# Keeping the weight preparation running for one or two more chunks, and storing the bf16 weight cache later

## The chip, the cores and the metric

One Trainium2 chip, eight NeuronCores. Every core runs the same program on its own eighth of the tokens (2048 rows of 4096) and reads its own copy of the weights and the mask. The metric is device time of the slowest of the eight cores, in microseconds (us).

## What is computed

Two matrix products of 4096 by 4096 over 16384 tokens, each between two layer norms, with a residual. Cut to what matters:

```python
def reference(x, weight1, mask, weight2, bias):
    block = mask.reshape(128, 32, 128, 32).sum((1, 3)) > 0          # 32x32 blocks
    w1 = weight1 * repeat(repeat(block, 32, 0), 32, 1)
    x = x + layernorm(einsum('bsk,nk->bsn', layernorm(x), w1))      # "layer 0"
    w2 = sign(weight2)
    x = x + layernorm(einsum('bsi,oi->bso', layernorm(x), w2) + bias)  # "layer 1"
    return x
```

Activations and weights enter as float32; the products run in bf16.

## The kernel before

**Tiling.** A core's 2048 rows are worked in 4 chunks (c = 0 to 3) of 512 rows, that is 4 row tiles of 128 (tt). A chunk runs layer 0, then layer 1. The weights of a layer come as 16 slabs (sl = 0 to 15) of 2048 by 512: slab sl covers output columns nsl = sl // 2 and input half kh = sl % 2. A slab is 64 matmuls (4 row tiles, 16 steps) into the four PSUM banks of pmm; after the second slab of a pair, VectorE copies the four banks to ARAW and takes statistics (L477 or L479, L486). The first slab of the next pair can't start before that copy.

**Where weights come from.** In chunk 0 a slab is read as float32 (4 MiB) in 8 quarters of 512 KiB through two staging buffers WST (issued on SyncE's queue, L346). VectorE multiplies each quarter with the expanded block mask BTE into the bf16 slab buffer WSL (layer 0, L375); ScalarE takes the sign (layer 1, L389). A quarter's load is issued when the conversion before the last has freed its buffer, so two loads at most are under way. There are two WSL buffers: the conversion of slab s+1 waits until the matmuls of slab s-1 are done, and the matmuls of slab s wait for its last quarter. GpSimd then stores the finished slab (2 MiB) to the cache c1m or c2m in HBM (L400). In chunks 1 to 3 a slab is one 2 MiB load from that cache (L415).

**The block mask.** For each nsl, `emit_mask_chain` has GpSimd load four 2 MiB pieces of the int32 mask into OS and XP (L230) and add neighbours (L250); then ScalarE (L264), TensorE (L274, L279) and VectorE (L288, L292) reduce and threshold, and GpSimd writes the result through HBM into BTE[nsl % 2] (L305, L314). Chains 0 and 1 come first; chain nsl = sl // 2 + 2 is emitted after the matmuls of each even slab sl up to 10.

**Order.** Each engine runs its instructions in the order in which the program emits them. For chunk 0, layer 0, VectorE has: conversion 0, conversion 1, threshold of chain 2, conversion 2, copies of pair 0, conversion 3, threshold of chain 3, conversion 4, copies of pair 1, and so on. GpSimd has: store of slab 0, store of slab 1, chain 2, store 2, store 3, chain 3, and so on.

**Between chunks.** The next chunk's x is normalized tile by tile: GpSimd loads (L511), VectorE takes statistics (L542 to L556), ScalarE normalizes (L576, L580), TensorE transposes (L204), ScalarE copies to HT (L214), and the matmuls of slab 0 for that row tile follow. Tile 0 is prepared during layer 1 of the chunk before; tiles 1 to 3 are not, since XS holds one tile. The output of the chunk before is finished by `emit_finalize` on VectorE (L710 to L736, stored from ScalarE's queue at L742, one buffer OS), emitted behind the matmuls of slab 0 and ahead of the copies of pair 0, which wait for its last instruction, as they overwrite ARAW. Between the layers `emit_a2` does the same for layer 1's input (L601 to L687).

Of the kernel before, what the change touches and what calls it, by code (L numbers as in the profile page):

```python
# [5 lines left out]
try:  # L6
# [9 lines left out]
BF16 = mybir.dt.bfloat16  # L16
# [8 lines left out]
NSL = 16  # L25
KTS = 16
NQ = 8
# [2 lines left out]
RSQ_MAGIC = 0x5F3759DF  # L30

SEMS = ["sW0", "sW1", "sWs0", "sWs1", "sX0", "sX1", "sY0", "sY1", "sM", "sM1", "sC0", "sC1",
        "sB", "sO", "sA",
        "vW", "vW2", "vMM", "vEv", "vSd", "vTr", "vTe", "vNm", "vSt", "vAs",
        "vDs", "vPs", "vMk", "vTp", "vBi", "vFi", "vXf"]

# [1 line left out]
def build():  # L38
    nc = bass.Bass("TRN2", target_bir_lowering=False)
# [10 lines left out]
    cm_d = [nc.dram_tensor("c1m", [NSL, 128, KTS * 512], BF16, kind="Internal"),  # L50
            nc.dram_tensor("c2m", [NSL, 128, KTS * 512], BF16, kind="Internal")]
    btd_d = nc.dram_tensor("btd", [128, 16], BF16, kind="Internal")

    es = contextlib.ExitStack()
    with es:
# [15 lines left out]
        BTE = [sb(f"BTE{i}", [128, 512], BF16) for i in range(2)]  # L71
# [37 lines left out]
        cachew_data = {}  # L109
        prev_ev = [None]  # L110
        bte_freed = {}
        bte_ready = {}

        def vds_edge(v, ins):
            m = inc(ins, "vDs", 1)
# [101 lines left out]
        def emit_mask_chain(nsl, first):  # L217
            halv = {}

            @blk.gpsimd  # L220
            def _(g):
                stg = [OSi32, XP[:, 0:8192].bitcast(I32)]
                ld = {}

                def issue(r):
                    rt = nsl * 4 + r
                    if rt == 0:
                        wt(g, bias_os_free)
                    sn = "sM" if rt % 2 == 0 else "sM1"
                    g.dma_start(stg[rt % 2][:, 0:4096],  # L230
                                mask_d[rt * 128:(rt + 1) * 128, :]
                                ).then_inc(sem[sn], 16)
                    cnt[sn] += 16
                    ld[r] = (sn, cnt[sn])

                issue(0)
                for r in range(4):
                    rt = nsl * 4 + r
                    if r + 1 < 4:
                        issue(r + 1)  # L240
                    wt(g, ld[r])
                    if r == 0 and nsl > 0:
                        g.wait_ge(sem["vAs"], nsl)
                    spans = [(0, 2048), (2048, 1024), (0, 512), (2048, 256),
                             (3072 + r * 128, 128)]
                    cur = stg[rt % 2][:, 0:4096]
                    for hstep in range(5):
                        dst_off, dst_n = spans[hstep]
                        a = cur.rearrange("p (a two) -> p a two", two=2)
                        ins = g.tensor_tensor(MHI[:, dst_off:dst_off + dst_n],  # L250
                                              a[:, :, 0], a[:, :, 1], op=OP.add)
                        m = inc(ins, "vPs", 1)
                        g.wait_ge(sem["vPs"], m[1])
                        cur = MHI[:, dst_off:dst_off + dst_n]
                halv[nsl] = ("vPs", cnt["vPs"])

            conv = {}

            @blk.scalar
            def _(s):  # L260
                wt(s, halv[nsl])
                if nsl >= 1:
                    s.wait_ge(sem["vTp"], 5 * (nsl - 1) + 1)
                ins = s.activation(COLRED[:, :], MHI[:, 3072:3584], AF.Identity)  # L264
                conv[nsl] = inc(ins, "vAs", 1)

            @blk.tensor
            def _(t):
                wt(t, conv[nsl])
                if first:  # L270
                    wt(t, bias_ptB_free)
                if nsl >= 1:
                    t.wait_ge(sem["vMk"], 2 * (nsl - 1) + 1)
                ins = t.matmul(ptB[0:4, 0:512], P4T[:, :], COLRED[:, :],  # L274
                               start=True, stop=True)
                inc(ins, "vTp", 1)
                t.wait_ge(sem["vMk"], 2 * nsl + 1)
                for r in range(4):
                    ins = t.transpose(ptB[:, :].bitcast(BF16)[:, 1024 + r * 4:  # L279
                                                              1028 + r * 4],  # L280
                                      BRT[0:4, r * 128:(r + 1) * 128],
                                      IDN[0:4, 0:4])
                    inc(ins, "vTp", 1)

            @blk.vector
            def _(v):
                v.wait_ge(sem["vTp"], 5 * nsl + 1)
                ins = v.tensor_scalar(BRT[0:4, :], ptB[0:4, 0:512], 0.0, None,  # L288
                                      OP.is_gt)
                inc(ins, "vMk", 1)  # L290
                v.wait_ge(sem["vTp"], 5 * nsl + 5)
                ins = v.tensor_copy(BT[:, 16 * nsl:16 * nsl + 16],  # L292
                                    ptB[:, :].bitcast(BF16)[:, 1024:1040])
                inc(ins, "vMk", 1)

            res = {}

            @blk.gpsimd
            def _(g):
                g.wait_ge(sem["vMk"], 2 * nsl + 2)  # L300
                g.wait_ge(sem["sB"], cnt["sB"])
                if nsl >= 2:
                    wt(g, bte_freed[nsl - 2])
                bteb = BTE[nsl % 2]
                g.dma_start(btd_d[:, :], BT[:, 16 * nsl:16 * nsl + 16]  # L305
                            ).then_inc(sem["sB"], 16)
                cnt["sB"] += 16
                g.wait_ge(sem["sB"], cnt["sB"])
                for a in range(4):
                    out_ap = bass.AP(bteb[:, :].tensor, 32 * a * 512,  # L310
                                     [[512, 32], [16, 32], [1, 16]])
                    in_ap = bass.AP(btd_d[:, :].tensor, a * 16,
                                    [[0, 32], [64, 32], [1, 16]])
                    g.dma_start(out_ap, in_ap).then_inc(sem["sB"], 16)  # L314
                    cnt["sB"] += 16
                res["m"] = ("sB", cnt["sB"])

            bte_ready[nsl] = res["m"]

        def emit_w_load_prep(c, layer, sl):  # L320
            su = state["slab_uses"]
            state["slab_uses"] += 1
            buf = WSL[su % 2]
            nsl, kh = sl // 2, sl % 2
            free_marks = []
            if su >= 2:
                free_marks.append(slab_done.get(su - 2))
                free_marks.append(cachew_use.get(su - 2))

            if c == 0:  # L330
                q_load = {}
                L1B = NSL * NQ

                @blk.sync
                def _(s):
                    for q in range(NQ):
# [1 line left out]
                        state["wst_uses"] += 1  # L338
                        prior = u - 2
                        if prior >= 0:  # L340
                            if prior >= L1B:
                                s.wait_ge(sem["vW2"], prior - L1B + 1)
                            else:
                                s.wait_ge(sem["vW"], prior + 1)
                        sn = "sW%d" % (u % 2)
                        s.dma_start(WST[u % 2][:, :],  # L346
                                    (w1s_d if layer == 0 else w2s_d)[
# [7 lines left out]
                if layer == 0:  # L355
                    @blk.vector
                    def _(v):
                        for q in range(NQ):
                            wt(v, q_load[q])
                            if q == 0:  # L360
                                wt(v, bte_ready[nsl])
                                for fm in free_marks:
                                    wt(v, fm)
                            j0 = q * KTQ
# [11 lines left out]
                            inc(ins, "vW", 1)  # L376
                        res["m"] = ("vW", cnt["vW"])
                        if kh == 1:
                            bte_freed[nsl] = ("vW", cnt["vW"])
                else:  # L380
                    @blk.scalar
                    def _(s):
# [10 lines left out]

                ready = res["m"]

                @blk.gpsimd
                def _(g):
                    wt(g, ready)
                    sn = "sC%d" % (su % 2)
                    g.dma_start(cm_d[layer][sl, :, :], buf[:, :]  # L400
                                ).then_inc(sem[sn], 16)
                    cnt[sn] += 16
                    cachew_use[su] = (sn, cnt[sn])
                    cachew_data[(layer, sl)] = (sn, cnt[sn])
            else:
                res = {}

# [1 line left out]
                def _(s):  # L409
                    for fm in free_marks:  # L410
                        wt(s, fm)
                    if c == 1:
                        wt(s, cachew_data[(layer, sl)])
                    sn = "sWs%d" % (su % 2)
                    s.dma_start(buf[:, :], cm_d[layer][sl, :, :]  # L415
# [331 lines left out]

        for c in range(NCH):
            t0 = c * TC
            if c == 0:  # L750
# [4 lines left out]
            else:  # L755
                emit_p0_part1(c, [1, 2, 3])
            p0_norm = emit_p0_part2(c)
            a2_norm = None

            for layer in range(2):  # L760
# [17 lines left out]
                def ht_mark(tt, _tb=tr_base):  # L778
                    return ("vTe", _tb + 2 * tt + 2)

                pend = emit_w_load_prep(c, layer, 0)
                for sl in range(NSL):
                    if sl + 1 < NSL:
                        nxt = emit_w_load_prep(c, layer, sl + 1)
# [65 lines left out]
```

## Time and profile before

| | us |
|---|---|
| median of the timed runs (2) | 3403.54 |
| lowest and highest | 3399.4, 3407.68 |
| the profiled execution | 3429.71 |
| its span on the slowest core (core 0) | 3428.3 |
| spans of all cores | 3365.8 to 3428.3 |

The profiled execution is read on core 0. "Span" is from its first to its last instruction. A granted clock of 1.00 in the profile is TensorE at 2.4 GHz, 0.50 is 1.2 GHz, and a value between is a stretch with both. TensorE is busy for 59% of the span, VectorE for 26%, ScalarE for 15%, GpSimd for 10%. Chunk 0 takes the time up to about 1499 us; chunks 1 to 3 share the rest.

### The profile page before, as it was taken

The numbers are of one execution on the slowest core, as the hardware profiler recorded it, in microseconds if no ns is written. First come the engines' busy times: TensorE is split into PE (matmuls) and PEld (weight loads), VectorE is DVE, ScalarE is ACT, GpSimd is POOL, SyncE is SP. The second block draws the span as 40 slices with busy tenths as digits, with TensorE's granted clock in tenths as the row PEclk, the third lists the DMA queues.
The fourth block names the chain that finished last, engine by engine and source line by source line (L and its number), as shares of the span: only waits on it lengthen the run. The fifth ranks groups of instructions, "written<-read, shape, count | busy, mean of one in ns | idle before, by whom it ended". The sixth has DMA issues, their size and how long they took to land.

```text
span 3428.3 us, 23912 instructions; the slowest of 8 cores (3365.8 to 3428.3 us)
## 1 busy us (share of the span) xinstructions
PE 2033.4 (59%) x9091; PEld 939.1 (27%) x9272; DVE 892.0 (26%) x1412; ACT 519.4 (15%) x340; POOL 340.5 (10%) x328
## 2 busy tenths in 40 slices
PE   1023113332624565564993897499489849947992
PEld 0011001110211222232442443244244424423440
DVE  0132112221440011124114122511412252142114
ACT  0120000000054333330005101100420020032000
POOL 4404432244000000000000000000000000000000
PEclk9986666665866777777996999699789969977896
DMA  3465566655725777754443344544335453341332
GB/s 123 135 200 187 191 212 222 189 183 184 247 108 174 239 241 238 220 201 172 158 161 123 123 172 148 189 138 155 130 123 172 158 186 147 147 147 74 123 147 98
DMA packets 72944, 573.12 MB, mean 167 GB/s; under 512 B 8800, under 2 KB 8816, under 8 KB 42112
## 3 DMA queue, kind: packets, MB, share of 16 engines
q1 hardware_dynamic: 51840, 343.96, 30.9%
q0 software_dynamic: 18688, 194.08, 16.1%
q10 hardware_dynamic: 2304, 33.56, 2.4%
q8 instruction: 75, 1.23, 0.1%
q14 instruction: 37, 0.30, 0.0%
HBM read 470.86 MB, written 100.70 MB: 167 GB/s over the span
## 4 chain that ended last, share of the span: by engine, by line
PE 39%; DMA 27%; DVE 12%; ACT 10%; POOL 7%; issue 5%; DVEq 0%; POOLq 0%; ACTq 0%; SPq 0%
PE pmm L456 37%; DMA WST<-w2s 10%; DMA WST<-w1s 8%; POOL MHI L250 6%; DMA OS<-mask 4%; DMA out<-OS 3%; DVE WSL L375 2%; DVE OS L736 2%; ACT WSL L389 2%; DMA XS<-x 2%; ACT HS L687 2%; ACT HS L656 2%; DVE BNST L542 1%; ACT HT L214 1%; DVE OS L733 1%
## 5 line engine op out<-in xcount | busy, mean ns | idle before, releaser
L456 PE MATMUL pmm<-WSL,HT 128*128 128x512 bf16 x8011 | 1903.9, 399 | 453.1 <-ACT WSL L389 196.0
L456 PEld LDWEIGHTS pmm<-WSL,HT 128*128 128x128 bf16 x8192 | 831.1, 102 | 1516.5 <-issue 699.7
L479 DVE TENSOR_TENSOR ARAW<-pmm,BIASF 128x512 bf16<-128x512 f32 x128 | 88.3, 692 | 928.8 <-PE pmm L456 928.8
L274 PE MATMUL ptB<-COLRED,P4T 128*4 128x512 bf16 x8 | 4.7, 585 | 498.7 <-ACT COLRED L264 498.7
L204 PE MATMUL ptA<-IDN,HS 128*128 128x128 bf16 x576 | 64.7, 302 | 351.5 <-ACT HS L687 238.5
L477 DVE CAST ARAW<-pmm 128x512 bf16<-128x512 f32 x128 | 85.7, 689 | 486.9 <-PE pmm L456 486.4
L375 DVE TENSOR_TENSOR WSL<-WST,BTE 128x1024 bf16<-128x1024 f32 x128 | 155.6, 1224 | 210.4 <-DMA WST<-w1s 209.4
L389 ACT ACTIVATE WSL<-WST 128x1024 bf16<-128x1024 f32 x128 | 134.9, 1056 | 254.6 <-DMA WST<-w2s 254.4
L656 ACT ACT_TABLE_LOAD x16 | 20.5, 1283 | 927.6 <-DVE XP L649 927.4
L486 DVE BATCH_NORM_STATS2 BNST<-ARAW 128x6 f32<-128x512 bf16 x256 | 158.3, 681 | 6.6
L204 PEld LDWEIGHTS ptA<-IDN,HS 128*128 128x128 bf16 x576 | 56.6, 140 | 364.8 <-issue 364.0
L274 PEld LDWEIGHTS ptB<-COLRED,P4T 128*4 128x4 bf16 x8 | 0.6, 80 | 503.1 <-issue 503.1
L250 POOL TENSOR_TENSOR MHI<-MHI 128x1024 int32<-128x1024 int32 (+3 forms) x128 | 126.1, 985 | 18.3
L264 ACT ACT_TABLE_LOAD x8 | 10.3, 1283 | 744.8 <-POOL MHI L250 744.8
L624 POOL DMA_DIRECT2D XS<-x x32 | 19.4, 605 | 1016.7 <-DVE XP L649 949.4
L288 DVE TENSOR_SCALAR BRT<-ptB 4x512 bf16<-4x512 f32 x8 | 5.4, 679 | 432.9 <-PE ptB L274 432.9
L542 DVE BATCH_NORM_STATS2 BNST<-XS 128x6 f32<-128x512 f32 x128 | 78.4, 679 | 143.3 <-DMA XS<-x 143.3
L214 ACT ACTIVATE HT<-ptA 128x2048 bf16<-128x2048 bf16 x36 | 67.6, 1877 | 275.1 <-PE ptA L204 275.1
L511 POOL DMA_DIRECT2D XS<-x x24 | 12.7, 531 | 613.6 <-ACT HS L576 563.9
L736 DVE TENSOR_TENSOR OS<-OS,ARAW 128x4096 f32<-128x4096 f32 x16 | 70.8, 4425 | 1.7
L250 POOL TENSOR_TENSOR MHI<-OS 128x2048 int32<-128x2048 int32 x16 | 57.6, 3599 | 108.4 <-DMA OS<-mask 108.3
L687 ACT ACTIVATE HS<-XP,AUX,RS 128x4096 bf16<-128x4096 bf16 x16 | 60.8, 3800 | 0.2
(56 smaller groups left out, 727.3 us busy)
## 6 DMA issues: line engine op xcount, KB each, us to landing
WSL<-c1m SPq DMA_DIRECT2D x48, 2048.0 KB, 9.5
WSL<-c2m SPq DMA_DIRECT2D x48, 2048.0 KB, 9.6
WST<-w1s SPq DMA_DIRECT2D x128, 512.0 KB, 4.8
WST<-w2s SPq DMA_DIRECT2D x128, 512.0 KB, 4.6
XS<-x POOLq DMA_DIRECT2D x56, 1024.0 KB, 6.1
OS<-mask POOLq DMA_DIRECT2D x16, 2048.0 KB, 10.4
XP<-mask POOLq DMA_DIRECT2D x16, 2048.0 KB, 12.6
c1m<-WSL POOLq DMA_DIRECT2D x16, 2048.0 KB, 9.6
```

Of the source, the lines that this page charges most:

```text
L204: ins = t.transpose(pt[:, j * 128:(j + 1) * 128], HS[:, ktg * 128:(ktg + 1) * 128], IDN[:, :])
L214: ins = eng.activation(dst, src, AF.Identity)
L250: ins = g.tensor_tensor(MHI[:, dst_off:dst_off + dst_n], a[:, :, 0], a[:, :, 1], op=OP.add)
L375: ins = v.tensor_tensor(dst, src, mk, op=OP.mult)
L389: ins = s.activation(buf[:, j0 * 512:(j0 + KTQ) * 512], WST[(wfirst + q) % 2][:, :], AF.Sign)
L456: ins = t.matmul(acc_bank(use8, nsl, tt), st_ap, mv_ap, start=(kh == 0 and j == 0), stop=(kh == 1 and j == KTS - 1))
L479: ins = v.tensor_tensor(dst, acc_bank(use8, nsl, tt), BIASF[:, nsl * 512:(nsl + 1) * 512], op=OP.add)
L486: ins = v.bn_stats(BNST[:, sslot * 48 + nsl * 6: sslot * 48 + (nsl + 1) * 6], ARAW[:, tt * D + nsl * 512: tt * D + (nsl + 1) * 512])
L542: ins = v.bn_stats(bn[:, (hf * 4 + q) * 6: (hf * 4 + q + 1) * 6], xb[:, q * 512:(q + 1) * 512])
L656: ins = s.activation(HS[:, :], XP[:, tt * D:(tt + 1) * D], AF.Square, accum_out=XSQ[:, tt:tt + 1])
L687: ins = s.activation(HS[:, :], XP[:, tt * D:(tt + 1) * D], AF.Identity, bias=AUX[:, 8 + tt:8 + tt + 1], scale=RS[:, 8 + tt:8 + tt + 1])
L736: ins = v.tensor_tensor(OS[:, :], OS[:, :], srcr, op=OP.add)
```

## The change

1. A slab goes on being read as float32 and converted in later chunks. `wr` is the chunk in which it is stored to the cache, and every chunk c up to wr converts it; only from wr + 1 on is it read from the cache. Layer 0: wr = 1 for slabs 0 to 5, 2 for slabs 6 to 15. Layer 1: wr = 0 for slabs 0 to 2, 1 for slabs 3 to 8, 2 for slabs 9 to 15. So 16 + 10 slabs of layer 0 and 13 + 7 of layer 1 are converted anew in chunks 1 and 2. Each slab is still stored once.
2. The expanded mask BTE of each nsl is stored to a new HBM tensor btea (128 KiB) by GpSimd in chunk 0, with a wait for the loads of BTE ahead of it, and is read back from SyncE's queue in the later chunks ahead of a pair's first slab.
3. For c >= 1, slabs 0 and 1 of layer 0 are emitted ahead of the statistics of x tiles 1 to 3, and slabs 2 and 3 behind them, ahead of slab 0's matmuls and `emit_finalize`. The conversions of slabs 2 and 3 wait for the matmuls of slabs 0 and 1 of the same chunk.

```diff
+                g.wait_ge(sem["sB"], cnt["sB"])
+                g.wait_ge(sem["sBw"], cnt["sBw"])
+                g.dma_start(btea_d[nsl, :, :], bteb[:, :]).then_inc(sem["sBw"], 16)
...
-        def emit_w_load_prep(c, layer, sl):
+        def emit_w_load_prep(c, layer, sl, slab_free=None):
...
-                free_marks.append(slab_done.get(su - 2))
+                free_marks.append(slab_free or slab_done.get(su - 2))
...
-            if c == 0:
+            if layer == 1:
+                wr = 0 if sl < 3 else (1 if sl < 9 else 2)
+            else:
+                wr = 1 if sl < 6 else 2
+
+            if c <= wr:
...
+                if layer == 0 and c >= 1 and kh == 0:
+                    @blk.sync
+                    def _(s):
+                        wt(s, bte_freed_p[nsl % 2])
+                        s.wait_ge(sem["sBw"], 16 * 8)
+                        sn = "sE%d" % (nsl % 2)
+                        s.dma_start(BTE[nsl % 2][:, :], btea_d[nsl, :, :]
+                                    ).then_inc(sem[sn], 16)
...
-                @blk.gpsimd
-                def _(g):
-                    wt(g, ready)
-                    ...
-                    g.dma_start(cm_d[layer][sl, :, :], buf[:, :]
+                if c == wr:
+                    @blk.gpsimd
+                    def _(g):
+                        wt(g, ready)
+                        ...
+                        g.dma_start(cm_d[layer][sl, :, :], buf[:, :]
...
             else:
+                vSd0, vMM0 = cnt["vSd"], cnt["vMM"]
+                def fwd_done(sl_prev):
+                    ...
+                pre_w.append(emit_w_load_prep(c, 0, 0))
+                pre_w.append(emit_w_load_prep(c, 0, 1))
                 emit_p0_part1(c, [1, 2, 3])
+                for sl2 in (2, 3):
+                    pre_w.append(emit_w_load_prep(c, 0, sl2,
+                                                  slab_free=fwd_done(sl2 - 2)))
```

## Rows read from the trace of the kernel before

**Rows 1.** Stretches of 50 us, core 0: busy time of each engine, clock, DMA.
```profile
core 0: us, PE busy (x) PEld busy (x) DVE busy (x) ACT busy (x) POOL busy (x), PEclk, DMA share, GB/s
...
750.00:800.00 50.00, 16.70 (x63) 6.85 (x64) 15.50 (x17) 0.00 (x0) 4.37 (x5) 0.64 0.80 266
...
1650.00:1700.00 50.00, 49.74 (x228) 22.67 (x232) 10.48 (x16) 0.00 (x0) 0.00 (x0) 1.00 0.42 142
```

**Rows 2.** Timeline of VectorE, chunk 0, layer 0: start, duration, idle before.
```profile
245.94 1.23 DVE L375 TENSOR_TENSOR WSL<-WST,BTE 128x1024 bf16<-128x1024 f32 x1 [2.08 <-DMA WST<-w1s]
...
303.64 0.17 DVE L292 COPY BT<-ptB 128x16 bf16<-128x16 bf16 x1 [0.51 <-PE ptB L279]
...
836.93 0.17 DVE L292 COPY BT<-ptB 128x16 bf16<-128x16 bf16 x1 [0.51 <-PE ptB L279]
...
857.09 1.22 DVE L375 TENSOR_TENSOR WSL<-WST,BTE 128x1024 bf16<-128x1024 f32 x1 [1.59 <-DMA WST<-w1s]
...
863.20 2.35 DVE L375 TENSOR_TENSOR WSL<-WST,BTE 128x1024 bf16<-128x1024 f32 x2
...
935.35 1.23 DVE L375 TENSOR_TENSOR WSL<-WST,BTE 128x1024 bf16<-128x1024 f32 x1 [1.06 <-DMA WST<-w1s]
```

**Rows 3.** Timeline of GpSimd, the same stage, one mask chain and what surrounds it.
```profile
461.98 0.56 POOL L400 DMA_DIRECT2D c1m<-WSL  x1 [27.64 <-DVE WSL L375]
...
503.96 3.60 POOL L250 TENSOR_TENSOR MHI<-XP 128x2048 int32<-128x2048 int32 x1 [0.20 <-POOL MHI L250]
507.70 4.37 POOL L250 TENSOR_TENSOR MHI<-MHI 128x1024 int32<-128x1024 int32 x4
517.11 0.57 POOL L305 DMA_DIRECT2D btd<-BT  x1 [5.04 <-DVE BT L292]
519.38 3.15 POOL L314 DMA_DIRECT2D BTE<-btd  x4 [1.71 <-DMA btd<-BT]
```

**Rows 4.** DMA issues of the whole span: KB each, median us to landing.
```profile
BTE<-btd POOLq DMA_DIRECT2D x32, 32.0 KB, 4.7
```

**Rows 5.** Timeline of ScalarE, chunk 0, layer 1: first and last of 128 conversions, two between.
```profile
1046.73 2.00 ACT L389 ACTIVATE WSL<-WST 128x1024 bf16<-128x1024 f32 x2
...
1354.93 1.06 ACT L389 ACTIVATE WSL<-WST 128x1024 bf16<-128x1024 f32 x1 [2.71 <-DMA WST<-w2s]
...
1365.29 1.06 ACT L389 ACTIVATE WSL<-WST 128x1024 bf16<-128x1024 f32 x1 [1.28 <-DMA WST<-w2s]
...
1480.70 1.06 ACT L389 ACTIVATE WSL<-WST 128x1024 bf16<-128x1024 f32 x1 [1.42 <-DMA WST<-w2s]
```

**Rows 6.** The staging tile WST in 1060 to 1500 us: landing of its loads.
```profile
DMA to landing us min/median/max: 3.4/4.6/12.5
```

**Rows 7.** Timeline of TensorE, chunk 0, layer 1, the matmuls of one slab.
```profile
1145.77 3.57 PE L456 MATMUL pmm<-WSL,HT 128*128 128x512 bf16 x8 [10.79 <-ACT WSL L389]
1149.56 12.23 PE L456 MATMUL pmm<-WSL,HT 128*128 128x512 bf16 x54 [0.22 <-issue]
```

**Rows 8.** Timelines at the start of chunk 1: VectorE, then GpSimd, ScalarE and TensorE.
```profile
1498.92 0.69 DVE L479 TENSOR_TENSOR ARAW<-pmm,BIASF 128x512 bf16<-128x512 f32 x1 [2.76 <-PE pmm L456]
...
1544.98 1.06 DVE L710 BATCH_NORM_AGGREGATE MV<-BNST 128x2 f32<-128x48 f32 x4
...
1605.30 4.43 DVE L736 TENSOR_TENSOR OS<-OS,ARAW 128x4096 f32<-128x4096 f32 x1
...
1514.55 0.53 POOL L511 DMA_DIRECT2D XS<-x  x1 [1.45 <-ACT HS L580]
...
1535.63 1.87 ACT L214 ACTIVATE HT<-ptB 128x2048 bf16<-128x2048 bf16 x1
...
1553.18 1.87 ACT L214 ACTIVATE HT<-ptB 128x2048 bf16<-128x2048 bf16 x1
...
1610.73 49.55 PE L456 MATMUL pmm<-WSL,HT 128*128 128x512 bf16 x217 [36.32 <-DVE ARAW L477]
```

More of the change, by code:

```diff
@@ L32 @@
 SEMS = ["sW0", "sW1", "sWs0", "sWs1", "sX0", "sX1", "sY0", "sY1", "sM", "sM1", "sC0", "sC1",
-        "sB", "sO", "sA",
+        "sB", "sO", "sA", "sE0", "sE1", "sBw",
         "vW", "vW2", "vMM", "vEv", "vSd", "vTr", "vTe", "vNm", "vSt", "vAs",
@@ L52, in build @@
     btd_d = nc.dram_tensor("btd", [128, 16], BF16, kind="Internal")
+    btea_d = nc.dram_tensor("btea", [8, 128, 512], BF16, kind="Internal")
     es = contextlib.ExitStack()
@@ L111, in build @@
         bte_freed = {}
+        bte_freed_p = {}
         bte_ready = {}
+        btea_w = {}
+        wst_sched = []
         def vds_edge(v, ins):
@@ L302, in _ @@
                 if nsl >= 2:
-                    wt(g, bte_freed[nsl - 2])
+                    wt(g, bte_freed[(0, nsl - 2)])
+                    wt(g, btea_w[nsl - 2])
                 bteb = BTE[nsl % 2]
@@ L316, in _ @@
                 res["m"] = ("sB", cnt["sB"])
-            bte_ready[nsl] = res["m"]
-        def emit_w_load_prep(c, layer, sl):
+                g.wait_ge(sem["sB"], cnt["sB"])
+                g.wait_ge(sem["sBw"], cnt["sBw"])
+                g.dma_start(btea_d[nsl, :, :], bteb[:, :]).then_inc(sem["sBw"], 16)
+                cnt["sBw"] += 16
+                btea_w[nsl] = ("sBw", cnt["sBw"])
+            bte_ready[(0, nsl)] = res["m"]
+        def emit_w_load_prep(c, layer, sl, slab_free=None):
             su = state["slab_uses"]
@@ L326, in emit_w_load_prep @@
             if su >= 2:
-                free_marks.append(slab_done.get(su - 2))
+                free_marks.append(slab_free or slab_done.get(su - 2))
                 free_marks.append(cachew_use.get(su - 2))
-            if c == 0:
-                q_load = {}
-                L1B = NSL * NQ
+            if layer == 1:
[3 more added lines that the diff above has]
+            if c <= wr:
+                q_load = {}
+                eng_sem = "vW" if layer == 0 else "vW2"
+                base = cnt[eng_sem]
+                for q in range(NQ):
+                    wst_sched.append((eng_sem, base + q + 1))
+                if layer == 0 and c >= 1 and kh == 0:
[6 more added lines that the diff above has]
+                                    ).then_inc(sem[sn], 16)
+                        cnt[sn] += 16
+                        bte_ready[(c, nsl)] = (sn, cnt[sn])
                 @blk.sync
@@ L340, in _ @@
                         if prior >= 0:
[L341 to L344, printed above, removed]
+                            ps, pv = wst_sched[prior]
+                            s.wait_ge(sem[ps], pv)
                         sn = "sW%d" % (u % 2)
@@ L360, in _ @@
                             if q == 0:
-                                wt(v, bte_ready[nsl])
+                                wt(v, bte_ready[(c, nsl)])
                                 for fm in free_marks:
@@ L378, in _ @@
                         if kh == 1:
-                            bte_freed[nsl] = ("vW", cnt["vW"])
+                            bte_freed[(c, nsl)] = ("vW", cnt["vW"])
+                            bte_freed_p[nsl % 2] = ("vW", cnt["vW"])
                 else:
@@ L394, in emit_w_load_prep @@
                 ready = res["m"]
-                @blk.gpsimd
-                def _(g):
-                    wt(g, ready)
-                    sn = "sC%d" % (su % 2)
-                    g.dma_start(cm_d[layer][sl, :, :], buf[:, :]
[L401 to L404, printed above, removed]
+                if c == wr:
+                    @blk.gpsimd
+                    def _(g):
+                        wt(g, ready)
+                        sn = "sC%d" % (su % 2)
+                        g.dma_start(cm_d[layer][sl, :, :], buf[:, :]
+                                    ).then_inc(sem[sn], 16)
+                        cnt[sn] += 16
+                        cachew_use[su] = (sn, cnt[sn])
+                        cachew_data[(layer, sl)] = (sn, cnt[sn])
             else:
@@ L411, in _ @@
                         wt(s, fm)
-                    if c == 1:
+                    if c == wr + 1:
                         wt(s, cachew_data[(layer, sl)])
@@ L749, in build @@
             t0 = c * TC
+            pre_w = []
             if c == 0:
@@ L755, in build @@
             else:
+                vSd0, vMM0 = cnt["vSd"], cnt["vMM"]
+                def fwd_done(sl_prev):
+                    if sl_prev < 0:
+                        return None
+                    if sl_prev % 2 == 0:
+                        return ("vSd", vSd0 + sl_prev // 2 + 1)
+                    return ("vMM", vMM0 + 4 * (sl_prev // 2 + 1))
+                pre_w.append(emit_w_load_prep(c, 0, 0))
+                pre_w.append(emit_w_load_prep(c, 0, 1))
                 emit_p0_part1(c, [1, 2, 3])
+                for sl2 in (2, 3):
+                    pre_w.append(emit_w_load_prep(c, 0, sl2,
+                                                  slab_free=fwd_done(sl2 - 2)))
             p0_norm = emit_p0_part2(c)
@@ L779, in ht_mark @@
                     return ("vTe", _tb + 2 * tt + 2)
-                pend = emit_w_load_prep(c, layer, 0)
+                if layer == 0 and pre_w:
+                    pend = pre_w[0]
+                    stash = pre_w[1:]
+                else:
+                    pend = emit_w_load_prep(c, layer, 0)
+                    stash = []
                 for sl in range(NSL):
                     if sl + 1 < NSL:
-                        nxt = emit_w_load_prep(c, layer, sl + 1)
+                        nxt = (stash[sl] if sl < len(stash)
+                               else emit_w_load_prep(c, layer, sl + 1))
                     ready, su = pend
```

## Prediction

> **What bounds the kernel now.** I read the spans of the cores first, then the table of 50 us stretches, and then the timelines of single engines where the table changes its pattern. Three patterns come out of it.
>
> In chunks 1 to 3 TensorE sets the pace wherever x is ready: its clock is full and 232 weight loads fit in 50 us, so a slab of 64 takes 50 x 64 / 232 = 13.8 us [rows 1]. A cached slab needs one 2 MiB load in that time, and nothing waits for it. So in these chunks there is no weight stall to remove.
>
> In chunk 0, layer 1, the conversion sets the pace. From the first to the last of 128 conversions it takes 1480.7 + 1.1 - 1046.7 = 435 us, 27.2 us a slab [rows 5], while the matmuls of a slab take 16.0 us [rows 7]. Two loads at most are under way, each lands after 4.6 us in the median [rows 6], and ScalarE needs 1.06 us more to free the buffer. Between two stores to the cache the conversions follow at (1365.29 - 1354.93) / 4 = 2.59 us [rows 5]; eight of them and the part of the table load that a slab shows give 21.6 us. A store to the cache gets in the way of the loads: (435 - 21.6) / 15 = 27.5 us for a slab behind a store, 5.9 us more.
>
> In chunk 0, layer 0, two things alternate that could overlap. VectorE converts a pair of slabs, GpSimd stands at the store of the second (27.6 us idle), and only then can it start the next mask chain; VectorE, whose next instruction is the threshold of that chain, is idle until the chain ends [rows 2, 3]. For the first pair that is from 247.2 to 303.6 us; then a pair comes every (836.93 - 303.64) / 5 = 106.7 us [rows 2], some 51 of it conversion and 55 chain.
>
> **The change part by part.** The sum is made against the profiled execution (3430 us, span 3428 us), which stands 0.8% above the median of the timed runs, 3404.
>
> *Chunk 0, layer 0: no stores.* GpSimd no longer stands at L400, so the chain runs beside the conversions. Chain 2 is then long done when VectorE reaches its threshold: the first wait shrinks from 56 us to about 1, a gain of 55. Of the chains behind it the floor is GpSimd's own round. From the end of the last store to the reduced mask it takes 512.1 - 462.5 = 49.6 us; to the copy to BT 4.2 more (it waits 5.04 us up to 517.1); then 5.4 us to the end of the BTE issues; and then the added wait, which stands until the four loads have landed (4.7 us, rows 4) and another 0.6 us to issue the store of btea [rows 3, 4]. That is 65 us. VectorE's own round is about 47 (next part but one). The DMA has to carry 8.4 MB of mask and 8.4 MB of weights in it: at 266 GB/s, the highest rate of any 50 us stretch of this stage, 63 us [rows 1]. With three bounds this close none is reached quite; I take 72. The lower end is 65. The upper end is a round in which the transfers run at 200 GB/s, about what a staging ring moves by itself (1.05 MB in 2 x 2.59 us, rows 5), with the other's traffic in its place: 84. Five rounds: 5 x (106.7 - 72) = 173 gained (113 to 208). The last four slabs, now 99 us with stores [rows 2], take about 93. Together 55 + 173 + 6 = 234.
>
> *The overlap on one memory port.* No row shows a GpSimd reduction and a conversion by L375 at the same time. GpSimd computes 3.60 + 4.37 = 8.0 us per mask piece, 32 us per chain [rows 3]; a pair's sixteen conversions are 19.6 us [rows 2]. If they could not overlap at all, ten or eleven conversions would fall into the chain and lengthen it by 13 us: 78 us a round, 30 us less gained. That is the second rival. The Trainium skill, "SBUF — State Buffer", on the shared port pair, says just this: a VectorE instruction with two SBUF inputs and a GpSimd instruction that reads SBUF take turns, the loser being blocked for the whole instruction. Both instructions here are of that kind. By the rule it would be 78 a round rather than 72; no row of before shows whether it holds.
>
> *Chunk 0, layer 1: 3 stores instead of 16.* Twelve slabs no longer follow a store: 12 x 5.9 = 71 gained.
>
> *A converted slab where a cached one was.* In layer 1 it costs 21.6 - 13.8 = 7.8 us, and 27.5 - 13.8 = 13.7 behind a store. In layer 0 VectorE also does the copies of a pair, and they stand between two conversions: 863.2 - 858.3 = 4.9 us [rows 2]. Two quarters are loaded meanwhile, so that I take 3.4 of it as lost: 46.6 for a pair without stores. With stores the four slabs of rows 2 show about 26.2 a slab, since the pause lies partly in the store's. Ends for the pace: a ring whose loads all land in the minimum of 3.4 us takes (3.4 + 1.06 + 0.6) / 2 x 8 = 20.2 us a slab [rows 6]; the slowest stretch without a store in rows 2 (837.2 to 858.3, first two quarters in hand) takes about 23.
>
> *Chunk 1, layer 0, its start.* Call the end of chunk 0's matmuls T = 1499 [rows 8]. VectorE now converts slabs 0 and 1 first: two quarters are in hand, a store comes between, T + 48. GpSimd has the stores of both slabs ahead of the x loads of tile 1, so these start at T + 48 too, behind a 2 MiB store: 5 us. Now an x load's issue to the end of its tile's copy to HT takes 1537.5 - 1514.6 = 23 us and the next tile follows after 17.6 [rows 8]: T + 76, 94, 111. The matmuls of slab 0 end at T + 117. Only then may conversion 2 start (21), and conversion 3 behind it: T + 160. The finish of the chunk before is behind both on VectorE. It now takes 1609.7 - 1545.0 = 65 us [rows 8], mostly because each tile waits for its own store from OS; the copies of pair 0 wait for it, and slab 2 for the copies: T + 227. Now slab 2 starts at 1610.7, T + 112 [rows 8]. So this start costs 115. Moving slabs 0 to 3 forward hides nothing in return, because the loads were hidden before. If the x loads are not delayed and the finish goes faster, it is 80.
>
> *Chunk 1, layer 0, the rest.* From slab 2: now 14 x 13.8 = 193. After: 14 for slab 2, then six pairs, 6 x 46.6 + 12 for two stores - 5 = 287, then 15 for the last matmuls: 316. Costs 123.
>
> *Chunk 1, layer 1.* Two cached slabs' matmuls 27.6, conversion 3 in 21.6, six behind a store 165, six more 130, last matmuls 14: 358 against 221. Costs 137.
>
> *Chunk 2.* Layer 0 from the end of slab 4: 21.6 + 9 x 26.2 + 15 = 272 against 11 x 13.8 = 152, 120. Layer 1 from the end of slab 7: 21.6 + 6 x 27.5 + 14 = 201 against 110, 90. Chunk 3 has nothing to convert and stays. So does chunk 2's start: its slabs 0 to 3 are cached, and SyncE issued those as early before. The read of BTE from btea is 128 KiB ahead of each second slab, issued while the pair before is at work: nothing, and some 3 us each if it were not covered.
>
> **Sum:** -234 - 71 + 115 + 123 + 137 + 120 + 90 = +280, or 3710 us for the profiled execution; less the 0.8%, 3682 us.
>
> **The rivals.**
>
> *Port or traffic keep more of the mask rounds (78 to 88 us each).* For it: the two engines have never run these together. Against it: three bounds lie at 47 to 65. Time: 3682 + 5 x 6 to 16 = 3712 to 3762.
>
> *The mask chain still doesn't overlap.* The threshold sits in VectorE's order behind a conversion, and the added waits make GpSimd stand for BTE. If something there still holds each chain until the pair is converted, only 61 of 234 is gained: 3682 + 173 = 3855. Against it: no wait that remains names a conversion later than two pairs back.
>
> *Cold matmuls.* With gaps between slabs TensorE's clock is at 0.50 after each gap. In chunk 0, layer 1, the first 8 matmuls take 3.57 us and the next 54 go at nearly full speed [rows 7], so 16.0 us stays under 21.6. If the clock stayed at the lower level, a slab would take 27.3 us and some 31 slabs without a store would cost 5.7 us more: 3682 + 177 = 3859.
>
> *Faster: the staged slabs keep up with the matmuls.* If, without the stores, a quarter followed every 13.8 / 8 = 1.73 us, all terms of converted slabs fall away, chunk 0, layer 1, falls to 16 x 13.8 = 221 (214 gained), and 234 + 214 - 115 = 333 is gained: about 3080. It decides below 2.0 us a quarter: the 46 slabs and the 16 of chunk 0, layer 1, have 496 quarters, and 280 / 496 = 0.56 us off each makes losses and gains equal. Against it: the smallest landing, 3.4 us, alone gives 1.7 with no conversion at all, and 2.5 with it [rows 6].
>
> **How the numbers follow.** The forecast gets 0.62, more mask rounds lost 0.20, no overlap 0.06, cold matmuls 0.05, faster 0.03; 0.04 is for what I have not seen, one quarter of it small enough to be no change or a gain. Range: the ring's lower end (20.2 a slab) takes some 85 off, the mask round at 65 another 35, the start at 80 another 35, not all at once: 3575. Upwards the rounds at 84 add 60 and the slower pace 40 to 60: 3800. Two per cent, 68 us, is about what a measurement of this kernel can tell from no change; slower by more than that 0.94, within it 0.03, faster 0.03.
>
> **What would show it.** Right: thresholds L288 some 72 us apart from the third on, with GpSimd at work in the conversions; conversions in layer 1 of chunk 0 at 2.6 us with three 2 MiB stores left; chunk 1 to 3's TensorE idle released by VectorE's and ScalarE's conversions, about 22 us a slab; in chunk 1 a gap ahead of slab 2 that ends with `emit_finalize` some 115 us later than now; chunk 3 unchanged. Wrong: a quarter's pace near 1.9 us, or landings that fall clearly below 3.4 us; a mask round near 107.

## The result

The changed kernel takes 3768.1 us in the median (11 runs), the kernel before 3415.0 (10 runs). The ratio is 1.104, 95% interval 1.101 to 1.107: the change costs about 353 us. The prediction was 3682 us, range 3575 to 3800.

In two of the 11 runs (3856 and 3861 us) and in the profiled execution one die ran at a lower clock, so the ratio is taken from the other nine runs, and the rows of the changed kernel below are those of core 2 (span 3765.9 us), on the undisturbed die.

First the groups of the changed kernel that the change bears on, by line, with mean ns of one and the idle time before them:

```profile
L485 PE MATMUL pmm<-WSL,HT 128*128 128x512 bf16 x8192 | 1977.5, 407 | 935.9 <-DVE ARAW L506 375.8 <-ACT WSL L417 356.2 <-DVE WSL L402 148.6
L402 DVE TENSOR_TENSOR WSL<-WST,BTE 128x1024 bf16<-128x1024 f32 x336 | 474.3, 1421 | 595.8 <-DMA WST<-w1s 555.7 <-PE pmm L485 39.0
L417 ACT ACTIVATE WSL<-WST 128x1024 bf16<-128x1024 f32 x288 | 303.5, 1056 | 498.6 <-DMA WST<-w2s 497.8
L254 POOL TENSOR_TENSOR MHI<-MHI 128x1024 int32<-128x1024 int32 (+3 forms) x128 | 159.2, 1244 | 18.4
```

There are 336 and 288 conversions where there were 128 and 128, and both engines wait for staging loads before most of them (253 waits for 336 conversions, 274 for 288). Two means tell more than the counts: a conversion by VectorE takes 1421 ns in the mean and took 1.22 us [rows 2], and GpSimd's small adds take 1244 ns where the same group of the kernel before has 985:

```profile
L250 POOL TENSOR_TENSOR MHI<-MHI 128x1024 int32<-128x1024 int32 (+3 forms) x128 | 126.1, 985 | 18.3
```

The spans of the stages, cut at the same instructions in both traces: the first of `emit_a2` (L601 before, L630 after), the first of `emit_finalize`, the last copy of chunk 0, and the first matmul of slab 2:

| stage | before, core 0 | after, core 2 | difference | predicted |
|---|---|---|---|---|
| up to the end of chunk 0, layer 0 | 956.6 | 742.8 | -213.9 | -234 |
| chunk 0, layer 1 | 542.3 | 483.7 | -58.6 | -71 |
| chunk 1's start, to slab 2 | 111.8 | 232.1 | +120.3 | +115 |
| rest of chunk 1, layer 0 | 198.7 | 323.8 | +125.1 | +123 |
| chunk 1, layer 1 | 348.0 | 500.3 | +152.3 | +137 |
| chunk 2's start | 66.5 | 66.5 | 0 | 0 |
| chunk 2, layer 0 | 199.7 | 327.7 | +128.0 | +120 |
| chunk 2, layer 1 | 348.5 | 453.4 | +104.9 | +90 |
| chunk 3 and the end | 656.2 | 635.6 | -20.6 | 0 |
| sum | 3428.3 | 3765.9 | +337.6 | +280 |

Chunk 3 has nothing of the change in it. Its gain of 21 us comes from core 0's clock in the trace of before, which stood at 0.81 to 0.84 for some 150 us of layer 1, 189 matmuls in 50 us against 233 in the same stage of the changed kernel; on six other cores of before this stage takes 629 to 636 us, as it does here. The first row is of before, the second of the changed kernel (columns as in [rows 1]):

```profile
3200.00:3250.00 50.00, 49.74 (x189) 20.71 (x191) 9.10 (x14) 0.00 (x0) 0.00 (x0) 0.81 0.34 126
```

```profile
3550.00:3600.00 50.00, 50.00 (x233) 22.70 (x232) 9.79 (x15) 0.00 (x0) 0.00 (x0) 1.00 0.39 147
```

Without chunk 3 the stages give +358, close to the 353 of the medians. The medians of each stage over all eight cores give nearly the same: -210, -55, +120, +128, +145, 0, +131, +97, and +4 for chunk 3.

**The mask rounds.** The copy of each reduced mask on VectorE in the changed kernel, the third and the last of eight; they answer to 303.64 and 836.93 in [rows 2]:

```profile
261.97 0.17 DVE L296 COPY BT<-ptB 128x16 bf16<-128x16 bf16 x1 [0.51 <-PE ptB L283]
...
625.83 0.17 DVE L296 COPY BT<-ptB 128x16 bf16<-128x16 bf16 x1 [0.51 <-PE ptB L283]
```

A round is (625.83 - 261.97) / 5 = 72.8 us, was 106.7, and was forecast at 72. One round on GpSimd, where [rows 3] had 49.6 us of chain behind a store:

```profile
423.44 0.56 POOL L234 DMA_DIRECT2D OS<-mask  x1
...
459.03 5.97 POOL L254 TENSOR_TENSOR MHI<-MHI 128x1024 int32<-128x1024 int32 x4
465.21 4.64 POOL L254 TENSOR_TENSOR MHI<-XP 128x2048 int32<-128x2048 int32 x1 [0.20 <-POOL MHI L254]
469.99 6.96 POOL L254 TENSOR_TENSOR MHI<-MHI 128x1024 int32<-128x1024 int32 x4
482.35 0.57 POOL L310 DMA_DIRECT2D btd<-BT  x1 [5.40 <-DVE BT L296]
...
493.87 0.58 POOL L324 DMA_DIRECT2D btea<-BTE  x1 [6.07 <-DMA BTE<-btd]
```

and VectorE in the same time:

```profile
455.41 7.41 DVE L402 TENSOR_TENSOR WSL<-WST,BTE 128x1024 bf16<-128x1024 f32 x2 [3.45 <-DMA WST<-w1s]
```

The chain now runs inside the conversions. Its four small adds take 6.0 to 7.0 us and not 4.37, and two conversions take 7.4 us and not 2.4. Of the conversions in 415 to 482 us the quickest takes 1.22 us and the slowest 4.57 (times in ns, min/median/max):

```profile
L402 DVE TENSOR_TENSOR WSL<-WST,BTE x15: 1224/1259/4574, 414.6 to 481.7; 128x1024 bf16<-128x1024 f32 x15
```

The added wait is there too, 6.1 us ahead of the store of btea.

**The pace of a converted slab.** ScalarE in the changed kernel: the first quarters of two slabs ten apart, chunk 0, layer 1, without stores; then of two slabs six apart in chunk 1, layer 1, each behind a store. They answer to [rows 5].

```profile
962.18 1.06 ACT L417 ACTIVATE WSL<-WST 128x1024 bf16<-128x1024 f32 x1
...
1189.86 1.06 ACT L417 ACTIVATE WSL<-WST 128x1024 bf16<-128x1024 f32 x1
...
1916.66 1.06 ACT L417 ACTIVATE WSL<-WST 128x1024 bf16<-128x1024 f32 x1
...
2088.22 1.06 ACT L417 ACTIVATE WSL<-WST 128x1024 bf16<-128x1024 f32 x1
```

That is 227.7 / 10 = 22.8 us and 171.6 / 6 = 28.6 us a slab, where 21.6 and 27.5 were forecast. Over the eight cores of the same execution the first is 22.3 to 22.8 us, the second 27.1 to 28.6. The end of one slab and the start of the next:

```profile
980.39 1.06 ACT L417 ACTIVATE WSL<-WST 128x1024 bf16<-128x1024 f32 x1 [2.01 <-DMA WST<-w2s]
983.14 1.28 ACT L417 ACT_TABLE_LOAD   x1 [1.69 <-DMA WST<-w2s]
984.43 1.06 ACT L417 ACTIVATE WSL<-WST 128x1024 bf16<-128x1024 f32 x1
```

Within those ten slabs a quarter follows the one before after 2.66 us in the mean, and the first quarter of a slab, with the table load ahead of it, after 4.16.

**Chunk 1's start.** T, the end of chunk 0's matmuls, is 1226.5, the start of VectorE's last copy. Behind it GpSimd's load of x tile 1 behind the second store, VectorE's finish, TensorE's slab 2; they answer to [rows 8]:

```profile
1226.48 0.69 DVE L508 TENSOR_TENSOR ARAW<-pmm,BIASF 128x512 bf16<-128x512 f32 x1 [2.76 <-PE pmm L485]
...
1278.27 0.54 POOL L429 DMA_DIRECT2D c1m<-WSL  x1 [26.20 <-DVE WSL L402]
1278.80 1.06 POOL L540 DMA_DIRECT2D XS<-x  x2
...
1398.44 1.06 DVE L739 BATCH_NORM_AGGREGATE MV<-BNST 128x2 f32<-128x48 f32 x4
1453.16 4.42 DVE L765 TENSOR_TENSOR OS<-OS,ARAW 128x4096 f32<-128x4096 f32 x1
...
1458.59 30.48 PE L485 MATMUL pmm<-WSL,HT 128*128 128x512 bf16 x128 [92.71 <-DVE ARAW L506]
```

The x loads begin at T + 52 (forecast 48), the finish at T + 172 (162), slab 2 at T + 232 (227). TensorE stands for 92.7 us ahead of slab 2.

### The profile page after: what moved, and what is told of

Its sections match the earlier page's. It is cut to its first block, busy times and chain, and to the rows that moved or that the text cites. A ratio compares the mean times of both kernels' runs of the same rounds, so it can differ in the third digit from the quotient of the medians.

```text
span 3811.4 us, 25453 instructions; the slowest of 8 cores (3729.3 to 3811.4 us)
## 1 busy us (share of the span) xinstructions
PE 2150.0 (56%) x9091; PEld 962.9 (25%) x9272; DVE 1206.2 (32%) x1620; ACT 713.9 (19%) x520; POOL 380.4 (10%) x336
## 4 chain that ended last, share of the span: by engine, by line
DMA 41%; PE 21%; DVE 14%; ACT 12%; POOL 6%; issue 5%; DVEq 0%; ACTq 0%; SPq 0%; POOLq 0%
PE pmm L485 20%; DMA WST<-w2s 18%; DMA WST<-w1s 14%; POOL MHI L254 6%; DVE WSL L402 4%; ACT WSL L417 4%; DMA OS<-mask 3%; DMA out<-OS 3%; DMA XS<-x 2%; DVE OS L765 2%; ACT HS L716 2%; ACT HS L685 2%; DVE BNST L571 1%; ACT HT L218 1%; DMA BTE<-btd 1%
## 5 line engine op out<-in xcount | busy, mean ns | idle before, releaser
L485 PE MATMUL pmm<-WSL,HT 128*128 128x512 bf16 x8011 | 2020.3, 416 | 956.0 <-DVE ARAW L506 378.9
L485 PEld LDWEIGHTS pmm<-WSL,HT 128*128 128x128 bf16 x8192 | 854.6, 105 | 2112.3 <-issue 1429.2
L402 DVE TENSOR_TENSOR WSL<-WST,BTE 128x1024 bf16<-128x1024 f32 x336 | 471.6, 1412 | 616.3 <-DMA WST<-w1s 576.3
L417 ACT ACTIVATE WSL<-WST 128x1024 bf16<-128x1024 f32 x288 | 303.7, 1056 | 472.4 <-DMA WST<-w2s 471.8
L254 POOL TENSOR_TENSOR MHI<-MHI 128x1024 int32<-128x1024 int32 (+3 forms) x128 | 161.2, 1259 | 18.3
L653 POOL DMA_DIRECT2D XS<-x x32 | 18.6, 583 | 862.6 <-DVE XP L678 845.5
L429 POOL DMA_DIRECT2D c1m<-WSL x16 | 8.5, 533 | 954.6 <-DVE WSL L402 954.6
L429 POOL DMA_DIRECT2D c2m<-WSL x16 | 8.5, 533 | 657.6 <-ACT WSL L417 657.6
L605 ACT ACTIVATE HS<-XS,AUX,RS 128x2048 bf16<-128x2048 f32 x16 | 33.5, 2093 | 160.3 <-DVE AUX L585 160.3
```

Of the source, the lines that this page charges most:

```text
L254: ins = g.tensor_tensor(MHI[:, dst_off:dst_off + dst_n], a[:, :, 0], a[:, :, 1], op=OP.add)
L402: ins = v.tensor_tensor(dst, src, mk, op=OP.mult)
L417: ins = s.activation(buf[:, j0 * 512:(j0 + KTQ) * 512], WST[(wfirst + q) % 2][:, :], AF.Sign)
L485: ins = t.matmul(acc_bank(use8, nsl, tt), st_ap, mv_ap, start=(kh == 0 and j == 0), stop=(kh == 1 and j == KTS - 1))
```

## The experiments

All times are medians beside runs of the kernel before on the same chip, which took 3417 us in the first four comparisons and 3406 in the last three.

### Layer 0 stored in chunk 0 again

```diff
             else:
-                wr = 1 if sl < 6 else 2
+                wr = 0
```

> The changed kernel with one line undone: layer 0's slabs are stored in chunk 0 again (wr = 0), layer 1's rule stays. If the stages add up as the two traces give them (chunk 0, layer 0, lost again: +214; chunk 1's start -120, its layer 0 -125, chunk 2's layer 0 -128): 3768 + 214 - 373 = 3609 us. Rival, that a good part of the loss is general (clock or traffic of all the stages) and not tied to converted slabs: above 3680 us.

Measured: 3601 us, ratio to the kernel before 1.056 (1.049 to 1.063). Forecast from the stages: 3609.

### Layer 1 stored in chunk 0 again

```diff
             if layer == 1:
-                wr = 0 if sl < 3 else (1 if sl < 9 else 2)
+                wr = 0
```

> The changed kernel with layer 1's slabs stored in chunk 0 (wr = 0), layer 0's rule kept. By the stages: chunk 0, layer 1, +59, chunk 1's layer 1 -152, chunk 2's -105: 3768 - 198 = 3570 us. Rival as in the run before: above 3640 us.

Measured: 3563 us, ratio 1.040 (1.036 to 1.044), forecast 3570. Each half of the change, undone alone, gives back what its stages in the table say, to within 8 us. The traces agree stage by stage (medians of eight cores): with layer 0 stored early its three later stages lie within 1 us of the kernel before, with layer 1 stored early so do layer 1's two. So the time lies in the stages with converted slabs, and the rival of a general loss by clock or traffic falls. Both halves alone are losses: layer 0's gain in chunk 0 is smaller than what its conversions cost in chunks 1 and 2.

### The kernel before, stores on another queue

```diff
-                @blk.gpsimd
+                @(blk.scalar if layer == 0 else blk.gpsimd)
                 def _(g):
                     wt(g, ready)
-                    sn = "sC%d" % (su % 2)
+                    sn = ("sD%d" if layer == 0 else "sC%d") % (su % 2)
```

> The kernel before, only that layer 0's stores of chunk 0 are issued from ScalarE's queue and not GpSimd's. Nothing is converted twice. If the gain of the change in chunk 0 comes from GpSimd no longer standing at the store, the mask rounds fall from 107 to about 82 us (72 as in the changed kernel, and 4.2 MB of stores more to move in each) and the first wait of 55 goes: 3415 - 178 = about 3237 us. Rival, that the gain came from the missing store traffic: rounds of 95 to 107, 3300 to 3415 us.

Measured: 3253 us, ratio 0.951 (0.947 to 0.955). The copies of the reduced masks on VectorE, third and last, and a 50 us stretch (columns as in [rows 1]):

```profile
265.35 0.17 DVE L292 COPY BT<-ptB 128x16 bf16<-128x16 bf16 x1 [0.52 <-PE ptB L279]
...
663.99 0.17 DVE L292 COPY BT<-ptB 128x16 bf16<-128x16 bf16 x1 [0.51 <-PE ptB L279]
```

```profile
350.00:400.00 50.00, 26.90 (x113) 11.23 (x110) 19.89 (x16) 0.00 (x0) 26.98 (x20) 0.76 0.85 285
```

A round is 398.6 / 5 = 79.7 us with the stores in it, at up to 285 GB/s (76.8 to 81.6 over the eight cores). So of the 34 us that the change takes off a round, 27 are had without taking the stores away, once GpSimd no longer stands at them: it stood for 16.6 and 27.6 us ahead of the two stores of a round, at 433.77 and 461.98 in the trace of before. Nothing had to be converted twice for the 27. The other 7 are what is left between this kernel and the changed one, and not the cost of the store's bytes alone: this kernel also lacks the added wait ahead of the store of btea, some 7 us of each round of the changed kernel, so that, as an estimate from both traces, bytes and later thresholds cost some 14. The run changes one thing more: on the pages the stores go from the queue q0, software_dynamic, to q10, hardware_dynamic. That the kind of queue plays no part is not shown; a run with the stores later in GpSimd's own order would tell.

### Three staging buffers in the changed kernel

```diff
+        WST.append(MHI[:, 0:1024].bitcast(F32))
+        def wbuf(u):
+            return u % 2 if u < 128 else (u - 128) % 3
...
-                        prior = u - 2
+                        prior = wprior(u)
```

The third buffer lies in MHI, and `wprior` gives u - 3 from chunk 0, layer 1, on. These are its main lines; the load and both conversions also take `wbuf(u)` as their buffer.

> The changed kernel with a third staging buffer (in the mask chain's scratch, free by then) from chunk 0, layer 1, on: three 512 KiB loads under way and not two. Theory, latency of two loads under way sets the slab's 22.6 us: a quarter follows about every 2.1 us, a slab takes 17 to 19 us, 62 slabs, and layer 0 less for its copies: about 3520 us (3480 to 3600). Rival, that the transfers themselves (all eight cores at 185 GB/s) are the limit: a load lands after 6.6 us and not 4.4, the pace stays, 3768 us.

Measured: 3484 us, ratio to the kernel before 1.018 (1.012 to 1.024), 284 us less than the changed kernel. Against the kernel before this is slower, but not clearly by 2%. ScalarE, first quarters of two slabs one apart in chunk 0, layer 1:

```profile
1025.75 1.06 ACT L428 ACTIVATE WSL<-MHI 128x1024 bf16<-128x1024 f32 x1
...
1042.04 1.06 ACT L428 ACTIVATE WSL<-WST 128x1024 bf16<-128x1024 f32 x1
```

and the landing of the loads into WST, first of the changed kernel in 960 to 1200 us, then of this one in 900 to 1100 us (on core 6, its slowest; loads into the third buffer land in 5.2 us in the median of 950 to 1200 us):

```profile
DMA to landing us min/median/max: 3.5/4.4/6.5
```

```profile
DMA to landing us min/median/max: 3.7/5.1/7.8
```

The slabs without a store go from 22.8 to 17.0 us (16.3 between the two shown), those behind a store from 28.6 to about 23. A third load under way lengthens the landing by 0.7 us and not by half, as it would if the transfers were the limit. So with two buffers the round trip of a load sets the pace, and the transfers (246 GB/s at 17.0 us a slab, 184 at 22.8) do not. It is faster than forecast (3520), and still not as fast as the kernel before: at 17 us the slab costs 3 us more than a cached one, at 23 us 9 more, and chunk 1's start stays long.

### Stores on another queue and three staging buffers, in the kernel before

The edits of the two runs above together; nothing is converted twice.

> The kernel before with layer 0's stores on ScalarE's queue, and a third staging buffer from chunk 0, layer 1, on. In the run of the changed kernel with three buffers a slab behind a store took 22 to 24 us, with two buffers 28.5. Sixteen slabs of chunk 0, layer 1: 16 x 5.3 = 85 us less than with the queue alone (3253): about 3170 us. Rival, that with a store behind every slab all eight cores reach the limit of the transfers (6.3 MB a slab at 230 to 240 GB/s): 26 to 27 us a slab, about 3220.

Measured: 3179 us, ratio 0.935 (0.931 to 0.939). It is the fastest kernel of this study, 227 us under the kernel before. Forecast were 3170, and 3220 if the transfers were the limit. With a store behind every slab of chunk 0, layer 1, the conversions run from 899.6 to 1274.4, 23.4 us a slab:

```profile
899.56 1.06 ACT L400 ACTIVATE WSL<-WST 128x1024 bf16<-128x1024 f32 x1
...
1273.37 1.06 ACT L400 ACTIVATE WSL<-WST 128x1024 bf16<-128x1024 f32 x1 [2.02 <-DMA WST<-w2s]
```

### The conversion off VectorE

ScalarE converts the quarters of chunk 0, layer 0, and the mask is left out there; all else is the changed kernel.

```diff
-                    @blk.vector
+                    @(blk.scalar if c == 0 else blk.vector)
...
+                            if c == 0:
+                                ins = v.activation(buf[...], WST[...], AF.Identity)
+                            else:
+                                ins = v.tensor_tensor(dst, src, mk, op=OP.mult)
```

The slices of `buf` and `WST` are left out above.

> The changed kernel, but in chunk 0, layer 0, ScalarE converts the quarters and leaves the mask out; VectorE doesn't touch them. Theory, VectorE's two-input conversion and GpSimd's adds exclude each other: without it GpSimd's four small adds of a mask piece take 4.4 us again and not 6.0 to 6.9, and the round falls from 72 to about 64 us: 5 x 8 = 40 us less, about 3730 us. Rival, that the transfers stretch the adds and the round: both stay, 3768 us.

Measured: 3756 us, ratio 1.102 (1.098 to 1.106) to a kernel before of 3406 us, against 1.104 for the changed kernel: no difference that this measurement can tell. But the trace does tell the mechanism. GpSimd's chain, and the third and last copy of a mask:

```profile
471.75 4.37 POOL L254 TENSOR_TENSOR MHI<-MHI 128x1024 int32<-128x1024 int32 x4
...
489.69 0.56 POOL L310 DMA_DIRECT2D btd<-BT  x1 [5.10 <-ACT WSL L403]
494.99 3.15 POOL L319 DMA_DIRECT2D BTE<-btd  x4 [4.74 <-DMA btd<-BT]
506.76 0.58 POOL L324 DMA_DIRECT2D btea<-BTE  x1 [8.62 <-DMA BTE<-btd]
```

```profile
277.39 0.17 DVE L296 COPY BT<-ptB 128x16 bf16<-128x16 bf16 x1 [0.52 <-PE ptB L283]
...
628.53 0.17 DVE L296 COPY BT<-ptB 128x16 bf16<-128x16 bf16 x1 [0.51 <-PE ptB L283]
```

The adds take 4.37 us again, exactly as in [rows 3]: the stretching came from VectorE's two-input conversions and not from the transfers. The round, though, is (628.53 - 277.39) / 5 = 70.2 us, 2.6 less and not 8. What happened to the rest is read from all five rounds, on core 2 in both traces. From the first add of a chain to its last it takes 36.1 us in the mean and took 42.7, so 6.6 us are gained. The wait for the first mask piece is 1.5 us longer. From the issue of the btd store to that of the btea store it is now 16.8 us in the mean and was 13.2 (17.1 in the round shown, 489.69 to 506.76, and 11.5 in the one shown of the changed kernel, 482.35 to 493.87, which is among its shortest). So most of the gain goes again in small transfers through HBM and mask loads that land later. Why they land later is not shown: 1.7 weight loads are under way in the mean from the btd store to the btea store, and 1.6 were. Over all eight cores the round is 69.9 us and was 71.7.

The 13 us of five rounds don't reach the end of the stage either. On ScalarE the first conversion stands behind the work on the x tiles and starts at 234.3 and not 220.0; chunk 0, layer 0, takes 736 us in the median of the cores and took 734. Both theories were half right. The exclusion is real, but in this stage little of the time depends on it.

### The finish ahead of conversions 2 and 3

```diff
-                for sl2 in (2, 3):
-                    pre_w.append(emit_w_load_prep(c, 0, sl2,
-                                                  slab_free=fwd_done(sl2 - 2)))
```

> The changed kernel with slabs 2 and 3 of each chunk's layer 0 prepared in their old place, behind the finish of the chunk before and not ahead of it; slabs 0 and 1 stay ahead. If the start of chunk 1 is long because the finish stands behind conversions 2 and 3, VectorE begins it right behind the x statistics (111 us after chunk 0's matmuls instead of 172), slab 2 starts at about 195 instead of 232, but conversion 3 then comes later: some 30 us less, about 3738 us. Rival, that the conversions cost the same wherever they stand: 3768 us. Chunks 2 and 3 shouldn't change.

Measured: 3741 us, ratio 1.098 (1.095 to 1.101), against an expected 3738. In its trace chunk 0's matmuls end at T = 1220, and VectorE and TensorE show

```profile
1328.03 1.06 DVE L739 BATCH_NORM_AGGREGATE MV<-BNST 128x2 f32<-128x48 f32 x4
...
1414.16 16.87 PE L485 MATMUL pmm<-WSL,HT 128*128 128x512 bf16 x63 [56.81 <-DVE ARAW L506]
```

the finish begins at T + 108 and slab 2 at T + 194, forecast 195. The gap ahead of slab 2 falls from 92.7 to 56.8 us. The place of conversions 2 and 3 in VectorE's order was worth 38 us at slab 2. In the rest of that layer 16 us go again, since conversion 3 comes later (medians of eight cores), which leaves 22. The whole runs say 18 to 27: 27 less than the changed kernel's 3768, but only 18 less of a loss against the runs of the kernel before made beside each. The two ratios' intervals, 1.095 to 1.101 here and 1.101 to 1.107 there, just touch, so the stages are the better evidence. The emission of slabs 0 and 1 ahead of the x statistics can't simply be undone: behind them VectorE would wait for x tiles whose buffers come free only when TensorE has done slab 0's part for the tile before, and slab 0 would wait for VectorE. That ordering was not run.

## Why the prediction was right

**What bounds each stage.** Right in all three. Chunks 1 to 3 had no weight stall to remove, a converted slab costs there what the ring takes beyond the matmuls, and undoing the change layer by layer gave the stages' sums back. No stage moved the other way from its forecast. The stages with the change in them cost 78 us more than forecast: +358 and not +280.

**The mask rounds.** Right in the serial order as cause: with the stores moved to another queue the rounds still fall to 79.7. Right in size too, 72.8 against 72, but that is luck in part. The 72 was a choice above three bounds, not a sum. One of them, 63 us by a highest rate of 266 GB/s, is no bound: other runs of this study moved up to 314 GB/s in a 50 us stretch. What stands behind the 72.8 is GpSimd's own round, forecast at 65: its adds are stretched by 7.7 us (42.7 and not 35.0), the way to the btea store is longer, and the wait for the first mask piece is 5 us shorter. The first wait did go, but the whole gave 303.6 - 262.0 = 42 us and not 55. Chain 2's mask loads now run beside the x loads, which land in 9.0 us in the median of eight and took 7.0, and the first conversion starts at 220.0 and not 199.6. The last four slabs gave 3 and not 6. With the rounds' 4 that is the 20 us between -234 and -214.

**The overlap on one port.** The rival was put at 78 us a round and 0.20. Its mechanism is there: two conversions in 7.4 us, four adds in 6 to 7. By the rule of the Trainium skill, "SBUF — State Buffer", in "Who interferes with whom", on the shared port pair, the two take turns for whole instructions; the trace agrees: the conversion that starts at 455.41, 0.14 us behind a GpSimd add of 3.61 us, takes 4.57 us and ends 1.1 us after that add, and the adds return to 4.37 us without VectorE's part. What failed is the price. I added 13 us to GpSimd's round as if nothing else stood beside it; the chain's adds lose 6.6 us, and the round without the conflict is 2.6 us shorter.

**The pace.** This is the term that was mis-sized, and only in layer 1. I took 2.59 us a quarter from the quickest four quarters of one slab and half of ScalarE's table load: 21.6 us. The slabs without stores show 22.8, because a quarter takes 2.66 us and the first one of a slab 4.16, the whole table load (1.28) and more on top (7 x 2.66 + 4.16 = 22.8). Layer 0, which has no table load, kept its forecast: 46.4 us for a pair without stores (forecast 46.6) and 26.5 us for a slab with them (26.2). Behind a store, layer 1's slabs took 28.6 us in chunk 1 and 29.8 in chunk 2, where 27.5 was forecast; other cores show 27.1 to 28.3 and 27.2 to 29.0, so part of this is core 2's own, and its cause stays open. By the table layer 1's stages cost 15 us more than forecast in chunk 1 and 15 in chunk 2, and gained 12 less in chunk 0: 42 of the 78. The mask rounds are 20, layer 0's stages 10 and chunk 1's start 5.

**Chunk 1's start.** Right, +120 against +115. Of its chain of causes the finish behind conversion 3 was tested: the run with the finish moved forward gave slab 2's new start to within 1 us. The conversions and the stores ahead of the x loads are read from the timelines alone.

**Cold matmuls.** They didn't come as a limit. In chunk 1, layer 0, the granted clock is 0.85, TensorE is busy for 38 of 50 us, and 150 weight loads fit in them, 21.3 us a slab:

```profile
1650.00:1700.00 50.00, 37.90 (x151) 15.77 (x150) 28.83 (x30) 0.00 (x0) 0.00 (x0) 0.85 0.60 179
```

**The faster rival.** It needed 2.0 us a quarter. Two buffers gave 2.85; only a third one brings it to 2.1, and even then the whole stays at 1.018 of the kernel before. The shortest landings in the two views above are 3.5 and 3.7 us, so the argument from 3.4 us held.

## What to carry to other kernels

A store that waits for another engine's result held back everything behind it on the engine that issues it, here for 44 us a round. Look for who is idle at the same time, and try the issue on an engine with nothing urgent behind it before paying for the gain with repeated work. A staging ring whose buffers all wait for one round trip is timed by that round trip: one more buffer was worth 284 us in the changed kernel, at no more bytes. When a cost is read from a ring, take whole slabs, with what happens once between two of them, and not its best stretch.

## What the runs showed of the hardware

A VectorE instruction with two SBUF inputs and GpSimd's adds lengthen each other, and the profile books it as busy time: the mean of L402 rose from 1.22 to 1.42 us over all 336 conversions (1.74 over the 128 of chunk 0, 1.22 over the rest) and that of the small adds from 985 to 1244 ns. Here a busy time that grew without a change of shape was a wait.

With two 512 KiB loads under way a core moved 184 GB/s and with three 246 GB/s, all eight cores at once, and a landing went only from 4.4 to 5.1 us in the median. With mask loads and stores beside them a core reached more in a 50 us stretch than the 266 GB/s that I had taken as the most: 285 in the row above, and 314 on core 3 of the kernel with both edits (500 to 550 us).

ScalarE loads its table again for each slab (36 loads of 1.28 us for 36 slabs of the changed kernel), though in 960 to 1200 us it computes nothing but signs. The load stands between two quarters of the ring.
